# Expert choice taken once, key halves put together, and later pieces cut in four, in the passage between two layers

### What is the reference?

```python
# L1 feed-forward: 8 experts, the two best of each row
gates = relu(layernorm(x @ gw1.T + gb1)) @ gw2.T + gb2
top_v, top_i = top_k(gates, 2)
onehot = (top_i[..., None] == arange(E))
counts = onehot.sum(axis=0)                 # over all 1024 rows
w = einsum('nke,nk,ke->ne', onehot, softmax(top_v), counts <= capacity)
x = x + x @ weight.T + lora(x, w)
# L2 attention: 32 heads of queries, 8 of keys and values
q, k, v = layernorm(x) @ Wq, ctx @ Wk, ctx @ Wv
x = x + softmax(q @ k.T / 4) @ v @ Wo
```

### Which lines change?

The choice of the two best experts is taken once over all eight batches, behind the last logits, and no longer in three parts; the counts are then one matmul. TensorE computes both halves of the keys ahead of the counts. The values of batches 4 to 7 are computed in four pieces between the scores of batch 0 instead of two pairs behind them. The copy of the row maxima into Q is four copies of 32x512 instead of one of 32x2048, and each transposed score waits for its own. GpSimd's fills (VE and the rows of KB) move behind the layer norms and the first keys, and on VectorE the order of weighing, LoRA, layer norm and queries changes.

```diff
...
         s.AGS, s.gw = carve(NB, 160), carve(NB, 8)
-        s.gcount, s.gallow = carve(3, 2, 8), carve(16)
+        s.gcount, s.gallow = carve(2, 8), carve(16)
         sb = sb_in(top)
...
     def pe_counts(pe):
-        pe.wait_ge(g_gap, len(GATE_PARTS))
+        pe.wait_ge(g_gap, 1)
         pe.wait_ge(xt_taken, TURN["A", 0])
-        for h in range(len(GATE_PARTS)):
-            last = nc.tensor.matmul(ps[:, XT, 0:16], s.ones[:, :], s.gcount[:, h, :, :].rearrange("p k e -> p (k e)"), start=(h == 0), stop=(h == len(GATE_PARTS) - 1))
-        last.then_inc(g_all, 1)
+        nc.tensor.matmul(ps[:, XT, 0:16], s.ones[:, :], s.gcount[:, :, :].rearrange("p k e -> p (k e)"), start=True, stop=True).then_inc(g_all, 1)

...

-    def pe_vectors(pe, h, pair):
+    def pe_vectors(pe, h, first, n):
         if h == 0:
...
         pe.wait_ge(v_done, h)
-        for b in (2 * pair, 2 * pair + 1):
+        for b in range(first, first + n):
             for c in range(DC):
                 last = nc.tensor.matmul(ps[:, T_BANK, b * P:(b + 1) * P], s.ctxT[:, c, 4 * h + b, :], s.wv2[:, c, :], start=(c == 0), stop=(c == DC - 1))
-        if pair:
+        if first + n == 4:
             last.then_inc(v_ready, 1)
...
         h, g = divmod(j, 4)
+        if j < 4:
+            pe.wait_ge(max_rows, 4 * b + j + 1)
         if j == 0:
-            pe.wait_ge(max_rows, b + 1)
             if b == 0:
...
             pe.wait_ge(big_in, BIG_IN)
-            pe.wait_ge(max_rows, 2)
+            pe.wait_ge(max_rows, 8)
         elif b >= 1:
             pe.wait_ge(e_taken, b)
-            pe.wait_ge(max_rows, min(b + 1, NB))
+            pe.wait_ge(max_rows, 4 * min(b + 1, NB))
         for c in range(DC):
...
         pe.wait_ge(xt_taken, TURN["D", b] + 1)
-        pe.wait_ge(max_rows, min(b + 3, NB))
+        pe.wait_ge(max_rows, 4 * min(b + 3, NB))
         pe.wait_ge(z_taken, b + 1)
...
     def act_gap(act):
-        act.wait_ge(g_gap, len(GATE_PARTS))
+        act.wait_ge(g_gap, 1)
         nc.scalar.activation(s.gsm[:, 9, :], s.gsm[:, 8, :], ACT.Exp).then_inc(g_exp, 1)
...
         act.wait_ge(max_turned, b + 1)
-        nc.scalar.activation(Q[96:128, b % 2, :, :], ps[96:128, SMALL, :].unsqueeze(1).broadcast_to([32, 4, 512]), ACT.Copy).then_inc(max_rows, 1)
+        for g in range(4):
+            nc.scalar.activation(Q[96:128, b % 2, g, :], ps[96:128, SMALL, :], ACT.Copy).then_inc(max_rows, 1)

...

-    def dve_gates_top(dve, link, h):
-        hid, sm, over, g, half, n = gate_views(h)
+    def dve_gates_top(dve, link):
+        sm, g = lambda k: s.gsm[:, k, :], lambda k: s.gg[:, k, :, :]
+        over = lambda k: sm(k).unsqueeze(2).broadcast_to([P, NB, E1])
         v = nc.vector
...
             link(v.tensor_reduce(sm(5 + k), g(0), AX.X, ALU.max))
-            link(v.tensor_tensor(g(3), g(0), over(5 + k, E1), ALU.is_equal))
-            link(v.tensor_tensor(g(3), g(3), first(n), ALU.mult))
+            link(v.tensor_tensor(g(3), g(0), over(5 + k), ALU.is_equal))
+            link(v.tensor_tensor(g(3), g(3), first(NB), ALU.mult))
             link(v.tensor_reduce(sm(7), g(3), AX.X, ALU.max))
-            link(v.tensor_tensor(g(1 + k), g(3), over(7, E1), ALU.is_equal))
-            link(v.tensor_reduce(s.gcount[:, h, k, :], g(1 + k).rearrange("p b e -> p e b"), AX.X, ALU.add))
+            link(v.tensor_tensor(g(1 + k), g(3), over(7), ALU.is_equal))
+            link(v.tensor_reduce(s.gcount[:, k, :], g(1 + k).rearrange("p b e -> p e b"), AX.X, ALU.add))
             if k == 0:
...
             pool_gates_rstd(pool, 2)
-            pool.wait_ge(t_taken, NB)
-            link["pool"](nc.gpsimd.memset(VE[:, :, :, :, :], 0.0))
+            pool_rstd(pool, "A", 0)
+            pool_rstd(pool, "A", 1)
+            pool_keys(pool, 0)
+            pool.wait_ge(kb_ready, 4)
             for p in range(2):
...
                 pool.wait_ge(neg_done, p + 1)
-            pool_rstd(pool, "A", 0)
-            pool_rstd(pool, "A", 1)
+            pool_rstd(pool, "A", 2)
+            pool_keys(pool, 1)
+            link["pool"](nc.gpsimd.memset(VE[:, :, :, :, :], 0.0))
             pool_vectors(pool, 0)
-            pool_keys(pool, 0)
-            pool_keys(pool, 1)
             pool_vectors(pool, 1)
-            pool_rstd(pool, "A", 2)
             for b in range(NB + 3):
...
             pe_keys(pe, 0)
+            pe_keys(pe, 1)
             pe_counts(pe)
-            pe_keys(pe, 1)
+            pe_vectors(pe, 0, 0, 2)
             pe_lora_turn(pe, 0)
-            pe_vectors(pe, 0, 0)
+            pe_vectors(pe, 0, 2, 1)
             pe_lora(pe, 0)
             pe_lora(pe, 1)
-            pe_vectors(pe, 0, 1)
+            pe_vectors(pe, 0, 3, 1)
+            pe_lora_turn(pe, 1)
             pe_turn(pe, "A", 0)
-            pe_lora_turn(pe, 1)
+            pe_lora(pe, 2)
             pe_queries(pe, 0)
             pe_turn(pe, "A", 1)
-            pe_lora(pe, 2)
-            pe_queries(pe, 1)
             pe_lora(pe, 3)
             pe_lora(pe, 4)
-            for j in range(2):
+            pe_queries(pe, 1)
+            pe_lora_turn(pe, 2)
+            for j in range(J):
                 pe_scores(pe, 0, j)
-            pe_lora_turn(pe, 2)
-            for j in range(2, J):
-                pe_scores(pe, 0, j)
-            for pair in range(2):
-                pe_vectors(pe, 1, pair)
+                if j in (1, 3, 5, 6):
+                    pe_vectors(pe, 1, (1, 3, 5, 6).index(j), 1)
             pe_max_turn(pe, 0)
...
                     act_turned(act, "M", b - 1)
+            act_keys(act, 0)
             act_gap(act)
-            act_keys(act, 0)
             act_keys(act, 1)
...
             act_vectors(act, 0)
+            act_lora(act, 1)
             act_turned(act, "A", 0)
-            act_lora(act, 1)
             act_queries(act, 0)
...
                 elif b == 7:
-                    dve_gates_top(dve, link["dve"], 0)
                     dve_gates_norm(dve, link["dve"], 1)
-                elif b == 8:
-                    dve_gates_logits(dve, link["dve"], 1)
                 if there(b - 2) and b - 2 < NB - 1:
                     dve_main(dve, b - 2)
+                if b == 8:
+                    dve_gates_logits(dve, link["dve"], 1)
                 if there(b):
...
                     dve_moments(dve, "M", b, t_added)
-            dve_gates_top(dve, link["dve"], 1)
             dve_gates_norm(dve, link["dve"], 2)
...
             dve_main(dve, NB - 1)
-            dve_gates_top(dve, link["dve"], 2)
+            dve_gates_top(dve, link["dve"])
             dve_keys(dve, 0)
...
             dve_weigh(dve, 0)
-            link["dve"](nc.vector.memset(s.m8[:, :, :, :, :], 0.0))
             dve_keys(dve, 1)
             dve_weigh(dve, 1)
-            dve_weigh(dve, 2)
             dve_lora(dve, 0)
...
             dve_moments(dve, "A", 1, w_added)
+            dve_weigh(dve, 2)
+            dve_lora(dve, 2)
             dve_layernorm(dve, "A", 1)
+            dve_moments(dve, "A", 2, w_added)
             dve_queries(dve, 0)
-            dve_lora(dve, 2)
-            dve_moments(dve, "A", 2, w_added)
             dve_lora(dve, 3)
...
             dve_layernorm(dve, "A", 2)
-            for j in range(3):
-                dve_max(dve, 0, j)
-            dve_queries(dve, 1)
-            for j in range(3, J):
+            link["dve"](nc.vector.memset(s.m8[:, :, :, :, :], 0.0))
+            for j in range(J):
                 dve_max(dve, 0, j)
             dve_split_max(dve, 0)
+            dve_queries(dve, 1)
             for b in range(NB + 3):
...
                 if C:
```

### What does the profiler show before the change?

One profiled execution on the slowest core, in us unless ns is written; L12 is line 12 of the kernel. 1 busy time (PEld: TensorE's weight loads), 2 busy tenths in 40 slices (PEclk: granted clock), 3 DMA queues, 4 the chain that ended last, 5 costly groups with the idle time before them and its releaser, 6 DMA issues. The chain is left out here.

```text
span 920.4 us, 11535 instructions
## 1 busy us (share of the span) xinstructions
PE 839.3 (91%) x3962; PEld 530.1 (58%) x3962; DVE 589.7 (64%) x1033; ACT 331.7 (36%) x542; POOL 230.3 (25%) x293
## 2 busy tenths in 40 slices
PE   7889999999659999998999999997789899999997
PEld 6534444443248888887887445644645655565444
DVE  4766777763478888884556713685466666857552
ACT  2556666665132222223342332211143243333311
POOL 3444455530022222211221000121112222322111
PEclk9989999999659999999999999997999999999999
DMA  8684444400131222224330930002321011101000
GB/s 230 230 250 146 165 166 164 163 24 1 65 113 58 91 92 92 97 85 136 113 93 23 376 134 0 1 1 66 91 97 25 11 47 47 35 28 31 12 12 23
DMA packets 34166, 83.63 MB, mean 91 GB/s; under 512 B 7170, under 2 KB 13188, under 8 KB 31012
## 3 DMA queue, kind: packets, MB, share of 16 engines
q1 hardware_dynamic: 31216, 79.34, 26.2%
q10 hardware_dynamic: 2900, 3.66, 1.3%
HBM read 65.54 MB, written 2.10 MB: 73 GB/s over the span
## 5 line engine op out<-in xcount | busy, mean ns | idle before, releaser
L506 DVE TENSOR_REDUCE mx<-ps 128x4 f32<-128x512 f32 x128 | 84.2, 685 | 40.0 <-PE ps L355 39.2
L845 POOL TENSOR_TENSOR RW<-RW,RB 128x1024 f32<-128x1024 f32 (+1 forms) x28 | 53.6, 1914 | 189.0 <-DMA RB<-in_base 189.0
L455 ACT ACTIVATE PT<-ps 128x512 f32<-128x512 f32 x128 | 73.1, 597 | 49.3 <-PE ps L376 48.8
L875 PE MATMUL ps<-XH,WH 128*128 128x512 f32 x224 | 69.8, 394 | 5.7 <-DVE WLO L865 5.7
L856 ACT ACTIVATE WH<-RB 128x1024 fp32r<-128x1024 f32 (+1 forms) x28 | 23.7, 846 | 142.0 <-DVE RB L862 105.0
L1917 POOL TENSOR_TENSOR be_var<-be_mv,eps 128x1 f32<-128x1 f32 x40 | 7.6, 190 | 267.4 <-DVE be_mv L1813 249.6
L1672 ACT ACTIVATE PT<-ps 128x512 f32<-128x512 f32 x64 | 38.2, 596 | 99.6 <-PE ps L1501 98.9
L875 PE MATMUL ps<-XH,WLO 128*128 128x512 f32 x224 | 69.4, 391 | 0.0
L875 PE MATMUL ps<-XLO,WH 128*128 128x512 f32 x224 | 69.4, 391 | 0.0
L376 PE MATMUL ps<-Q,KB 128*128 128x512 f32 x128 | 65.1, 529 | 4.6 <-ACT Q L459 2.6
L355 PE MATMUL ps<-KB,Q 96*128 96x512 f32 x128 | 57.2, 463 | 11.7 <-DVE mx L506 7.4
(11 more groups left out here) (307 smaller groups left out, 1771.7 us busy)
## 6 DMA issues: line engine op xcount, KB each, us to landing
SW<-in_w SPq DMA_DIRECT2D x7, 1536.0 KB, 6.9
SB<-in_base SPq DMA_DIRECT2D x7, 1536.0 KB, 10.1
Q<-QH SPq DMA_DIRECT2D x120, 64.0 KB, 2.0
RW<-in_w SPq DMA_DIRECT2D x14, 512.0 KB, 3.6
RB<-in_base SPq DMA_DIRECT2D x14, 512.0 KB, 4.5
Q<-QL SPq DMA_DIRECT2D x60, 64.0 KB, 2.0
RW<-in_w SPq DMA_DIRECT2D x14, 256.0 KB, 2.9
RB<-in_base SPq DMA_DIRECT2D x14, 256.0 KB, 3.3
```

The source lines that it names most:

```text
L455: nc.scalar.activation(s.PT[:, j % DEPTH, :], ps[:, 2 + j % 2, :], ACT.Exp, scale=SCALE).then_inc(exp_done, 1)
L506: nc.vector.tensor_reduce(s.mx[:, q, g, 0:HL], ps[:, j % 2, :].rearrange("p (h k) -> p h k", h=HL), AX.X, ALU.max).then_inc(s_taken, 1)
L845: nc.gpsimd.tensor_tensor(part(s.RW, first, p), part(s.RW, first, p), part(s.RB, first, p), ALU.subtract).then_inc(diff_done, 1)
L875: last = nc.tensor.matmul(ps[:, 4 * p + 2 * m + h, :], w[:, p, m, c * P:(c + 1) * P], x[:, c, 4 * h:4 * h + 4, :].rearrange("p b t -> p (b ...
```

### How long did it take before?

| what | value |
|---|---|
| time, median of 3 runs | 923.52 us (922.94 to 923.71) |
| profiled execution: its time, its span | 922.2 us, 920.4 us |
| TensorE busy over the span | 839.3 us (91%) |
| VectorE, ScalarE, GpSimd busy | 589.7, 331.7, 230.3 us |
| TensorE busy and granted clock, 610 to 620 us | 8.30 of 10 us, 1.00 |
| the same, 620 to 630 us | 4.05 of 10 us, 0.70 |
| the same, 630 to 640 us | 10.00 of 10 us, 0.79 |
| the same, 650 to 660 us | 7.69 of 10 us, 0.90 |
| choices of experts on VectorE (L1771 to L1779) | 601.25 to 604.20, 613.63 to 616.58, 623.96 to 626.79 us |
| copy of the row maxima (L1676), 32x2048 | 8 of 1.87 us, the first at 664.77 us |
| exponential of a 128x512 tile (L1672) | 0.60 us |

### Did it help?

The kernel now needs 1.7% less time.

| | time, median | ratio to before (95% interval) | profiled span |
|---|---|---|---|
| before | 923.23 us (922.52 to 923.71) | | 920.4 us |
| after | 907.96 us (907.45 to 909.46) | 0.9834 (0.981 to 0.9858) | 906.2 us |

The kernel is 15.3 us faster (medians of four runs each); 11.5 had been forecast. The page after, in part: span and busy time by engine.

What follows compares the result with a forecast made beforehand. The prediction took a serial chain up to the first transposed scores, not an engine, to bound the kernel. Gains of 8 + 1 + 3 = 12 us, less 0.5 for collisions, gave 11.5: 912.0 us, range 907.0 to 917.5.

Steps and rivals of the forecast that it cites:

- the forecast of faster: The whole kernel: the change makes it faster, predicted 912.0 us, chance 0.93 (same 0.04, slower 0.03).
- The first half: Up to the LoRA turn: one choice of experts, fills moved, keys at full clock; the turn starts 7.5 to 8 us sooner.
- The mechanism of the fills: At the last logits: without GpSimd's fills, two small VectorE operations no longer take 1.1 us instead of 0.2.
- One us ahead of the scores: Between LoRA turn and first scores: 1 us more gained, since less LoRA work stands ahead of the scores.
- The values in gaps: Batch 0's scores: later values, 4.72 us of TensorE, fill gaps left by the row maxima; some 3 us should vanish.
- The copies in four: First transposed scores start about 1.2 us sooner; the exponential waits for all four copies, so in later batches nothing is counted.
- The deduction: Taken from the summed gain of 12 us: 0.5 us off for new collisions, leaving 11.5.
- The sum: Gain over the whole kernel: 8 + 1 + 3 = 12 us, less 0.5 for new collisions: 11.5.
- The forecast way to a slower time: Four copies delay all eight batches' first exponential by 0.5 us, 4 us, while the passage gives under 2: 925.5 us.

### Why the forecast of faster was right, and the gain larger than its sum

**The main cause.** The passage is one serial chain, from the last gates by the counts, the keys and the LoRA turn to the first transposed scores, and the change shortens its first half. With the keys' order, the choice in three parts and GpSimd's fills all put back, and the rest of the change left in, the kernel took 918.21 us, against 907.96 with the whole change and 923.23 without it: 10.25 of the 15.3 us. In the traces, counted from an instruction of VectorE ahead of the change (the large products of the gates of batches 0 to 2, at 594.69 us before and 593.88 after), it is 8.49 of 13.4 us at the end of the span. Some of the cost is of that kernel's own making: its LoRA turn comes 1.8 us later than in the kernel before, since the first values stand ahead of it. No single one of the three carries the gain: alone, putting back the keys cost 1.9 us, the choice 4.1 (the interval of each overlaps the one after the change), the fills nothing measurable. By the traces their delays at the LoRA turn (4.15, 3.00 and 1.73 us) nearly add up to the delay of all three (10.22). The other 5 us are the rest of the change, of which the values' and the copies' places were put back one at a time; no run put back the order of LoRA and of VectorE's work.

**The first half was forecast rightly.** The prediction counted 7.5 to 8 us up to the LoRA turn, because VectorE would have one choice of experts instead of three, the fills of GpSimd would leave the logits, and both halves of the keys would run at full clock while TensorE waited. Counted from the gates' products, the LoRA turn came 8.4 us earlier (39.95 to 31.55): 3.7 up to the counts and 4.7 from there. TensorE's wait for the counts fell from 5.95 to 0.57 us, and the second half of the keys, 6.65 us before, is now part of a block in which both halves take 7.03. Of the two choices that went, only the second stood in the way: with the choice back in three parts the counts came 2.6 us later, not twice the 2.9 us of a choice.

**The mechanism of the fills was right, and worth nothing alone.** The prediction had them slow two operations of the last logits, 1.1 us instead of 0.2. With GpSimd's fills put back alone ahead of the layer norms, two small VectorE operations took 1.10 and 1.04 us instead of 0.22 and 0.20, and the LoRA turn came 1.73 us later; the time stayed at 907.77 us. The delay survived to the first transposed score (1.80 us) and was gone by the third (0.26 us), as TensorE's clock did not fall there.

**One us ahead of the scores: near in size, by another cause.** About 1 us was forecast between the LoRA turn and the first scores, because less LoRA work would stand there; it was 1.55 (17.93 to 16.38 us). But the LoRA matmuls of 128x512 there are the same ten in both traces (1.88, 1.02 and 1.88 us), and after the change one more LoRA turn of 0.49 us stands ahead of the scores. What went are 16 of the 32 matmuls of the first values. These are TensorE's rows of those values, before and then after; the LoRA turn starts at 634.64 and 625.43:

```profile
634.85 1.95 PE L1452 MATMUL ps<-hidden_weights,ctxT 128*128 128x128 f32 x16
...
638.36 1.95 PE L1452 MATMUL ps<-hidden_weights,ctxT 128*128 128x128 f32 x16
```

```profile
622.59 2.03 PE L1450 MATMUL ps<-hidden_weights,ctxT 128*128 128x128 f32 x16
...
625.70 1.06 PE L1450 MATMUL ps<-hidden_weights,ctxT 128*128 128x128 f32 x8
...
628.32 1.05 PE L1450 MATMUL ps<-hidden_weights,ctxT 128*128 128x128 f32 x8
```

The first 16 now run ahead of the turn, where TensorE still idles 0.81 us behind them for VectorE. This is read from the traces; no run put it back alone.

**The values in gaps: near in size, with the clock's help.** The prediction had 3 us for values of batches 4 to 7 computed in gaps between the scores. From the first scores to the turn of the row maxima the traces show 11.47 us before and 7.28 after, 4.2 less. With the values alone put back behind the scores this stretch took 10.24 us, so 2.96 us go with their place. The waits for row maxima that came back add up to 1.37 us; by an estimate, 1.6 more are the clock, which was down to 0.50 in that kernel while the 32 matmuls of the values took 5.36 us (at full clock 16 took 1.95). So the gaps gave less than half of the 3 us. The 4.72 us that the prediction started from held some of the lower clock too. The other 1.2 of the 4.2 the prediction left out: by the traces it is work that stood between the scores before, a LoRA turn on TensorE and the queries' low part on VectorE, and has moved. No run put that back.

**The copies in four: left out of the sum.** The prediction saw that the first transposed score could start about 1.2 us sooner, and then counted none of it, because the exponential stands behind all four copies on ScalarE. That covers only the later batches. In the passage the step from the turn of the row maxima to the first transposed score went from 2.65 to 1.07 us, 1.6 less. With one copy put back, the first transposed score came 1.35 us later, and the third still 1.29 and the end 1.38. So the loop gains nothing, as forecast, but the passage gains once.

**The deduction was too small.** 0.5 us was taken off for new collisions. From the first to the third transposed score 1.6 us of the gain were lost, at TensorE's clock. The six LoRA matmuls there took 3.82 us, against 2.94 with the fills put back, where the clock had not fallen. The loop lost another 0.7 us, which is not shown to be of the change: among the kernel after it and the six with something put back the loop took 248.3 to 251.5 us, though they differ there in the copies alone.

**The sum.** The terms measured are 8.4 + 1.55 + 4.2 + 1.6 = 15.7 us at the first transposed score, against 12 forecast, and 13.4 at the end of the two profiled executions. The medians differ by 15.3, which puts 907.96 us into the range (907.0 to 917.5), 1 us from its end. The 1.9 us between 13.4 and 15.3 stand outside the stretch that was counted: about 0.8 ahead of the gates' products, where the eight traces differ by up to 2.6 us (593.64 to 596.19) with the same code, and 1.0 since the profiled execution of before took 922.2 us where the median is 923.23. The forecast way to a slower time, a loss of 0.5 us in each of eight batches by the four copies, did not come: with one copy put back the loop behind the third transposed score took 249.88 us and with four 249.79.

What stays open is when TensorE's clock falls at the first transposed scores. After the change, with one copy put back, and with the choice in three, it fell there, and the stretch from the first to the third took 6.2 to 6.3 us; with the keys, the fills or the values put back, and with keys, choice and fills together, it did not, and the stretch took 4.7. TensorE's own work and the two waits ahead of it (1.23 and 0.68 us) are the same after the change and with the keys or the fills put back. No run tried to set it.

### What carries over to other kernels?

Where straight code joins two loops, follow the chain and not the engines. An engine that idles for one late operand should be given the independent work that stands behind it. Price each step up to the next point where all is joined again (here the first transposed score), count what a first batch gains apart from what a loop gains, and test parts that act on one chain together as well as alone: alone each may look worth little, because a later stretch can give its delay back. And count traces from a row that the change does not touch, since executions already differ ahead of it.

### What did the runs show of the hardware?

**A delay can be paid back by the clock.** TensorE's granted clock has two levels, 1.2 and 2.4 GHz (0.50 and 1.00 of full speed; a slice between them, as 0.56, holds some of both). With GpSimd's fills put back ahead of the layer norms the passage reached the first transposed score 1.80 us later, and the kernel was no slower (0.17 us at the end of the span). The stretches at that point, after the change and with the fills put back:

```profile
648.00:650.00 2.00, 0.40 (x4) 0.22 (x4) 1.56 (x4) 0.74 (x2) 0.00 (x0) 1.00 0.00 0
650.00:652.00 2.00, 1.83 (x6) 1.57 (x7) 0.00 (x0) 1.97 (x5) 0.00 (x0) 0.56 0.26 66
```

```profile
650.00:652.00 2.00, 0.41 (x5) 0.24 (x5) 1.38 (x4) 0.73 (x3) 0.00 (x0) 1.00 0.00 0
652.00:654.00 2.00, 2.00 (x8) 1.26 (x9) 0.18 (x1) 1.98 (x5) 0.00 (x0) 1.00 0.29 74
```

In both TensorE is busy 0.40 and 0.41 us of the 2 us ahead of the stretch. In the first the clock then falls, in the second it does not. The Trainium skill, "TensorE: Matmul & The Clock Gate", in its part on the HAM clock gate, says that the level follows how busy the array has lately been and that one kernel can therefore meet it differently from run to run. These rows fit that, with nearly the same work and another level, though of two kernels; they do not show what sets the level.

**GpSimd's copies hold VectorE's small operations, its memset does not.** During the two copies of 32x1024 (2.14 us together), which read and write SBUF, VectorE's operations of 128x64 took 1.10 and 1.04 us; beside the memset of 0.52 us they took 0.23 and 0.22. The Trainium skill, "SBUF — State Buffer", section "Who interferes with whom", says that a VectorE instruction with two inputs in SBUF contends with a GpSimd instruction that reads SBUF and not with one that only writes it, and the page's summary says that the second one to issue waits until the first has finished. The trace agrees for the first of the two operations, which has two inputs: 1.10 us beside copies of about 1.07 each (half of 2.14). The second, of 1.04 us, has one input, so this sentence does not cover it; the trace alone shows that it was held.

**Four copies cost little more than one.** Four ScalarE copies of 32x512 took 2.04 us from the first start to the last end, one of 32x2048 took 1.87.
